# A macaron layer of two routed expert stages around a retention block: the first stage copies its input in DRAM and adds the bias later

**Profiler page.** The page is one execution under the profiler, slowest core; times in us unless marked ns, Lnnn a source line. Parts: engine busy times, 40 slices in busy tenths (PEclk is TensorE's granted clock), DMA queues, the critical chain, the costliest instruction groups (busy, mean ns, idle before and its releaser), DMA issues.

```text
span 2336.8 us, 57451 instructions
## 1 busy us (share of the span) xinstructions
PE 2152.2 (92%) x22468; PEld 1894.5 (81%) x22468; DVE 1347.5 (58%) x3307; ACT 1007.5 (43%) x2141; POOL 1151.5 (49%) x911
## 2 busy tenths in 40 slices
PE   6849999999999995999999999629999999999997
PEld 5839999999999995777777777529999999999996
DVE  7745555555555552578888887625555555555552
ACT  4433434444444442445555565324344444343442
POOL 5754787544444433223444343353878544444443
PEclk9999999999999998999999999759999999999999
DMA  9943555444444434012211111222545444444442
GB/s 319 177 109 46 92 86 91 96 99 81 99 81 99 81 73 110 28 39 75 74 41 57 68 65 57 92 97 44 87 92 83 106 81 99 81 99 81 99 82 28
DMA packets 129220, 203.92 MB, mean 87 GB/s; under 512 B 28656, under 2 KB 105328, under 8 KB 122864
## 3 DMA queue, kind: packets, MB, share of 16 engines
q0 software_dynamic: 57344, 67.42, 19.8%
q1 hardware_dynamic: 71696, 133.95, 19.0%
HBM read 132.36 MB, written 69.21 MB: 86 GB/s over the span
## 4 chain that ended last, share of the span: by engine, by line
PE 84%; DVE 6%; issue 3%; POOL 3%; DMA 2%; ACT 1%; POOLq 0%; SPq 0%; DVEq 0%; ACTq 0%
PE bank L593 30%; PE bank L604 30%; PE bank L676 10%; PE bank L764 3%; PE bank L582 2%; PE bank L797 2%; POOL slot_table L360 1%; PE bank L732 1%; PE bank L747 1%; PE bank L782 1%; PE bank L836 1%; DVE ln_st L1273 1%; PE bank L694 1%; DMA slot_table<-in_slots 1%; POOL ln_rs L353 1%
## 5 line engine op out<-in xcount | busy, mean ns | idle before, releaser
L1034 ACT ACTIVATE h<-bank 128x512 f32<-128x512 f32 x512 | 305.8, 597 | 854.0 <-PE bank L593 852.0
L1547 DVE CAST hh<-h 128x512 fp32r<-128x512 f32 x512 | 226.1, 442 | 690.7 <-ACT h L1034 686.7
L604 PE MATMUL bank<-w2h,hh 128*128 128x256 f32 x2048 | 582.0, 284 | 0.0
L604 PE MATMUL bank<-w2h,hl 128*128 128x256 f32 x2048 | 579.4, 283 | 0.0
L604 PE MATMUL bank<-w2l,hh 128*128 128x256 f32 x2048 | 579.2, 283 | 0.0
L389 POOL DMA_INDIRECT xe<-xn_rows,tab x256 | 274.6, 1073 | 284.6 <-issue 259.9
L604 PEld LDWEIGHTS bank<-w2h,hh 128*128 128x128 f32 x2048 | 390.9, 191 | 19.1
L593 PE MATMUL bank<-xh,w1h 128*128 128x512 f32 x1024 | 406.3, 397 | 0.0
L593 PE MATMUL bank<-xl,w1h 128*128 128x512 f32 x1024 | 405.6, 396 | 0.0
L604 PEld LDWEIGHTS bank<-w2l,hh 128*128 128x128 f32 x2048 | 391.2, 191 | 17.1
L593 PE MATMUL bank<-xh,w1l 128*128 128x512 f32 x1024 | 399.5, 390 | 0.0
(11 more groups left out here) (200 smaller groups left out, 3317.0 us busy)
## 6 DMA issues: line engine op xcount, KB each, us to landing
stg<-in_L_ffn_w SPq DMA_DIRECT2D x64, 1024.0 KB, 5.9
xa<-in_L_attn_x SPq DMA_DIRECT2D x8, 1024.0 KB, 14.1
xn_rows<-xa SPq DMA_DIRECT2D x8, 1024.0 KB, 28.1
xb<-acc SPq DMA_DIRECT2D x8, 1024.0 KB
xr<-acc SPq DMA_DIRECT2D x8, 1024.0 KB, 5.2
xn_rows<-xn_r SPq DMA_DIRECT2D x8, 1024.0 KB, 4.1
out_rows<-xr SPq DMA_DIRECT2D x8, 1024.0 KB, 4.6
slot_table<-pay,idx POOLq DMA_INDIRECT x256, 12.1
```

What stands on the lines that cost most here:

```text
L604: last = pe.matmul(o, a[:, fj, s], c[:, fj, :], start=(fj == 0 and n == 0 and t % 2 == 0), stop=(fj == FJ - 1 and n == 2), skip_group_chec ...
L1034: act.activation(h32[fj % 2][:], bank[fj % 2][:], ACT.Gelu_apprx_tanh).then_inc(f.gelu, 1)
L1547: dve.tensor_copy(hh[:, fj, :], h32[fj % 2][:]).then_inc(f.hh, 1)
```

**Timings so far.**

- median of 3 runs: 2343.85 us (2340.64 to 2346.76)
- profiled execution: 2339.01 us, its span 2336.8 us
- busy share of the span: PE 92%, PEld 81%, DVE 58%, POOL 49%, ACT 43%
- PE busy in 50 to 125 us (first stage): 59.90 of 75 us
- POOL busy in 50 to 125 us: 59.23 of 75 us
- DMA engines' busy share in 50 to 125 us: 1.04 to 1.06 by stretches of 25 us
- PE busy in 200 to 900 us (first expert stage): 700 of 700 us
- slot scatters L360: 256, mean 1054 ns on POOL, median 12.1 us from issue to landing
- accumulating scatters L404: 256, mean 1654 ns on POOL

**Task.**

```python
x = x + 0.5 * ffn(layernorm(x))          # first expert stage
x = x + attention(layernorm(x))          # retention with decay mask, gate, projection
x = x + 0.5 * ffn(layernorm(x))          # second expert stage

def ffn(x):
    scores = softmax(x @ router_w)
    weights, experts = top_k(scores, 2)
    out = 0
    for k in range(2):                    # each choice has its own slots, filled in token order
        y = dispatch(x, experts[:, k])    # gather <= 1024 tokens per expert, gelu(xe @ w1) @ w2, scatter
        out = out + y * weights[:, k][:, None]
    return out + bias
```

**Change tried.** The first stage no longer adds half the bias: SyncE copies the input to the accumulator from DRAM to DRAM. The bias is added by 64 indirect transfers of GpSimd, three behind each expert group from the ninth on; GpSimd's group loop of the first expert stage is written out for that. The rank products of batch b-1 and the exponents come behind the last logits of batch b, instead of behind the first logits. A row of the slot table is 64 bytes instead of 8. GpSimd waits for the first slot table only; the second is initialised at the end of the stage. In both expert stages the transposes of the second group stand behind the sixth up-projection of the first group instead of ahead of all.

```diff
-        slot_d = [nc.dram_tensor(f"slot_table{r}", [SLOTS, 2], fp32).ap() for r in range(2)]
+        slot_d = [nc.dram_tensor(f"slot_table{r}", [SLOTS, ROW], fp32).ap() for r in range(2)]
...
-            def biased_store(b):
-
-                sp.wait_ge(R[0].half, b + 1)
-                sp.dma_start(acc1_w[b, :, :, :], (xr, xb, xn_r)[b % 3][:]).then_inc((R[0].stored, R[0].stored1, R[0].stored2)[b % 3], 16)
+            def input_copy(b):
+
+                sp.dma_start(acc1_w[b, :, :, :], x_w[b, :, :, :]).then_inc(R[0].stored, 16)
...
+            for b in range(3, 6):
+                normal_store(b)
+                input_copy(b - 3)
+                input_copy(b)
             normal_store(6)
             normal_store(7)
+            input_copy(6)
+            input_copy(7)
+            sp.dma_start(slot_d[1], slots_in).then_inc(S0.slot1, 16)
...
             pool.wait_ge(S0.slot0, 16)
-            pool.wait_ge(S0.slot1, 16)
...
-                        in_=pay[:, b, n, :], in_offset=None, bounds_check=SLOTS - 1, oob_is_err=False)\
+                        in_=pay_rows[:, b, 2 * n:2 * n + ROW], in_offset=None, bounds_check=SLOTS - 1, oob_is_err=False)\
...
+                def biases(p, j):
+
+                    g = p * GE + j
+                    some = range(3 * (g - BIAS_GROUP), min(3 * (g - BIAS_GROUP) + 3, B * NT))
+                    if r == 0 and g >= BIAS_GROUP and some:
+                        held(pool, f.add, (g + 1) * GT * 16)
+                        for n in some:
+                            b, t = n // NT, n % NT
+                            pool.indirect_dma_start(
+                                out=acc1, out_offset=bass.IndirectOffsetOnAxis(ap=pay[:, b, t, 0:1].bitcast(u32), axis=0),
+                                in_=hbias[:], in_offset=None, compute_op=ALU.add,
+                                bounds_check=ROWS - 1, oob_is_err=True).then_inc(S0.biased, 16)
...
                         add(p, j, last and j == GE - 1)
+                        if r == 0:
+                            biases(p, j)
...
                     if j >= 1:
                         first_logits(b, j - 1)
-                    if b >= 1 and j == 1:
-                        first_counts(b - 1)
                 first_logits(b, NT // 2 - 1)
+                if b >= 1:
+                    first_counts(b - 1)
             first_counts(B - 1)
...
                 transposes(0, GT * 16, None)
-                transposes(1, GT * 16, KC)
                 pe.wait_ge(f.w1l, FJ)
                 pe.wait_ge(f.xl, KC)
                 for fj in range(FJ):
                     up(0, fj, None if fj < 2 else fj - 1)
+                    if fj == 5:
+                        transposes(1, GT * 16, KC)
...
-            def first_half(b):
-                if b >= 3:
-                    dve.wait_ge((R[0].stored, R[0].stored1, R[0].stored2)[b % 3], b // 3 * 16)
-                dve.tensor_tensor((xr, xb, xn_r)[b % 3][:], xa[:, b], hbias[:].unsqueeze(1).to_broadcast([P, NT, C]), ALU.add).then_inc(R[0].half, 1)
...
             for b in range(B):
                 if b + 2 < B:
                     first_stats(b + 2)
-                    first_half(b + 2)
+                if b == 0:
+                    norm_shift(R[0], ln0[1], 1)
                 first_choices(b)
                 first_places(b)
                 slot_entries(0, b)
...
+ROW = 16
+BIAS_GROUP = 8
```

More of the change, by code:

```diff
@@ L123, in macaron_kernel @@
         sel = sb("sel", [P, 8, RT])
-        pay = sb("pay", [P, B, RT, 2])
+        pay_rows = sb("pay", [P, B, 2 * RT + ROW - 2])
+        pay = pay_rows[:, :, 0:2 * RT].rearrange("p b (n w) -> p b n w", w=2)
         idx = sb("idx", [P, B, RT], u32)
-        tab = sb("tab", [P, GE, GT, 2])
+        tab = sb("tab", [P, GE, GT, ROW])
         with ExitStack() as mem:
@@ L163, in macaron_kernel @@
         nth = fill_numbers()
-        S0 = sems("setup", "const vec hvec rw zero acc_z out_z xn_z slot0 slot1 rope wraw wT wTh wTl bias memset base passed")
+        S0 = sems("setup", "const vec hvec rw zero acc_z out_z xn_z slot0 slot1 rope wraw wT wTh wTl bias biased memset base passed")
         X0 = [ctx.enter_context(nc.semaphore(f"first_x{b}")) for b in range(B)]
         RN = "lnst lnmv lnrv lnrs lnnm xn xnst exp link pay scat scat1 stored half "
-        R = [sems(f"route{r}", RN + ("trp xT xT_r sm sm_r cnt stored1 stored2", "x")[r]) for r in range(2)]
+        R = [sems(f"route{r}", RN + ("trp xT xT_r sm sm_r cnt", "x")[r]) for r in range(2)]
         F = [sems(f"ffn{r}", "w1raw w2raw w1h w1l w2h w2l tab0 tab1 tab2 tab3 xe0 xe1 xT xh xl up gelu hh hl down y add")
@@ L235, in attention_weights @@
                 sp.dma_start(wraw[:, 8:10, :], w_proj.rearrange("(j p) c -> p j c", p=P)).then_inc(S0.wraw, 16)
-            biased_store(0)
-            biased_store(1)
             sp.dma_start(slot_d[0], slots_in).then_inc(S0.slot0, 16)
-            sp.dma_start(slot_d[1], slots_in).then_inc(S0.slot1, 16)
-            biased_store(2)
             normal_store(0)
             attention_weights()
-            biased_store(3)
             normal_store(1)
             ffn_weights(0)
-            biased_store(4)
             normal_store(2)
             spare_rows()
[L250 to L255, removed]
+            for b in range(3, 6):
+                normal_store(b)
+                input_copy(b - 3)
+                input_copy(b)
             normal_store(6)
             normal_store(7)
+            input_copy(6)
+            input_copy(7)
+            sp.dma_start(slot_d[1], slots_in).then_inc(S0.slot1, 16)
             def ffn(r):
@@ L400, in add @@
                         held(pool, f.add, p * (GE * GT * 16) + j * GT * 16)
+                    elif r == 0:
+                        held(pool, R[0].stored, B * 16)
+                        held(pool, S0.bias, 1)
+                    if r == 0 and p * GE + j > BIAS_GROUP:
+                        held(pool, S0.biased, min(3 * (p * GE + j - BIAS_GROUP), B * NT) * 16)
                     for t in range(GT):
@@ L407, in add @@
                             bounds_check=ROWS - 1, oob_is_err=True).then_inc(f.add, 16)
[L410 to L414, removed]
+                if r == 1:
                     held(pool, R[1].stored, B * 16)
@@ L426, in pair @@
                         add(p, j, last and j == GE - 1)
+                        if r == 0:
+                            biases(p, j)
                         if late and late[j] is not None:
                             scatter(r, late[j], SECOND)
+                pair(0, False, (0, 1, 2, 3))
+                pair(1, False, (4, 5, 6, 7))
                 if r == 0:
-                    pair(0, False, (0, 1, 2, 3))
-                    pair(1, False, (4, 5, 6, 7))
-                else:
[L436 to L439, removed]
+                    for p in range(2, NP - 1):
+                        pair(p, False, None)
+                else:
+                    with pool.Fori(2, NP - 1) as p:
+                        pair(p, False, None)
                 pair(NP - 1, True, None)
@@ L512, in sequence @@
                 half_bias(b - 1, 1)
+            pool.wait_ge(S0.slot1, 16)
             for b in range(-1, B + 2):
@@ L844, in logits @@
                 if b == 0:
-                    pe.wait_ge(S0.base, 5)
+                    pe.wait_ge(S0.base, 6)
                 o, full = claim("logits", b, 0)
@@ L1003, in _ @@
                 act.wait_ge(R[0].lnnm, b + 1)
-                act.wait_ge(R[0].half, b + 1)
                 for j in range(NT // 2):
@@ L1009, in _ @@
                         first_evac(b, j - 1)
-                    if b >= 1 and j == 1:
-                        exponents(R[0], b - 1)
                 first_evac(b, NT // 2 - 1)
+                if b >= 1:
+                    exponents(R[0], b - 1)
             exponents(R[0], B - 1)
@@ L1056, in ffn @@
                     high1(fj)
-                split_x(0, 1)
                 act.wait_ge(f.w2raw, 16)
@@ L1060, in ffn @@
                     high2(fj)
-                split_x(1, 2)
+                split_x(0, 1)
                 for fj in range(FJ):
                     gelu(0, fj, fj + 1, None if fj < 2 else fj - 1)
+                    if fj == 5:
+                        split_x(1, 2)
                 def pair(p, last):
@@ L1480, in start_route @@
                 if r == 0:
+                    dve.memset(pay_rows[:, :, 2 * RT:], 0.0).then_inc(S0.base, 1)
                     for k in range(TOPK):
                         dve.tensor_copy(pay[:, :, k * NT:(k + 1) * NT, 0].bitcast(u32), K_["ids"].rearrange("p (b t) -> p b t", b=B)).then_inc(S0.base, 1)
-                dve.wait_ge(S0.base, (3, 6)[r])
+                dve.wait_ge(S0.base, (4, 7)[r])
                 if r == 0:
@@ L1501, in _ @@
             dve.tensor_scalar(hbias[:], hbias[:], 0.5, None, ALU.mult).then_inc(S0.bias, 1)
-            dve.wait_ge(S0.bias, 1)
-            first_half(0)
-            norm_shift(R[0], ln0[0], 0)
```

(12 more changed lines are left out.)

**Outcome.** Run time stayed within half a per cent, up by 0.15%.

The changed kernel took 2348.54 us (median of 34 runs, 2342.60 to 2359.03), the kernel before 2345.50 us in as many (2338.55 to 2350.84): ratio 1.0015, 95% interval 1.0008 to 1.0022. It is slower by 2 to 5 us. In a later set of runs, beside 2339.81 us of the kernel before, it took 2349.68 us: 1.0045 (1.0031 to 1.0060). The sign is the same, the size is not: the changed kernel differs by 1 us between the two sets, the kernel before by 6. The profiled execution of after took 2352.01 us, its span 2350.0 us.

What follows compares the result with a forecast made beforehand. Expert groups were taken as TensorE-bound and unchanged, so the stages' start times count: last scatter about 10 us later, minus 7 for landing, minus 5.6 for the second tile, about minus 2 to 3; forecast 2342 us, range 2329 to 2355.

Steps and rivals of the forecast that it cites:

- no longer waiting for the second gathered tile: Start of both expert stages: first up-projection skips a 3.2 us wait, perhaps 2.8 us in each stage, minus 5.6 us.
- scatters that land sooner: Ahead of both expert stages: 64-byte rows let the last scatter land in about 4 us, not 7.69; minus 7 us.
- forecast sum of 2 to 3 us gained: Whole kernel: last scatter about 10 us later, against minus 7 and minus 5.6; about minus 2 to 3 us, no change.
- GpSimd sets the pace of the first stage: Before the first expert stage: 13.71 us per batch, one scatter stretched to 2.57 us against mean 1.05, half bias taken as cause.
- one serial loop of 14.8 us: First stage: moved rank products chain the batches, 14.8 us each, 1.1 us longer; about 6 us over six batches.
- The last scatter was forecast about 10 us later: End of first stage: 6 us from six batches, another 6 from batch 6's scatters after the last logits, 2 given back.
- The 2 us that an earlier start was to give back: First stage: the earlier start gives back 2 us against the two delays of 6 us.
- The bias additions, which could have cost 22 us: First expert stage: 64 additions in GpSimd's queue; passing the group's 23.4 us by 1 us for 22 groups gives about 2364 us.

**Why the prediction was wrong.**

The main cause of the outcome is the place of the rank products. They were moved behind all logits of the next batch, while the shift that ScalarE's normalising of batch b+2 waits for is still written after batch b has been placed, and placing needs the rank products of b. With them put back and all else changed, the kernel took 2327.12 us, 0.9954 of the kernel before, where the whole change has 1.0015 in 34 runs and 1.0045 in six later ones: a difference of 14 to 21 us, and 22.2 us at the first up-projection of the trace. With them alone moved in the kernel before, the ratio was 1.0057. Everything else in the change, taken together, is a gain, and this one part spends it all.

The prediction had this loop and very nearly its length. What it got wrong are savings that it set against the loop: 5.6 us from no longer waiting for the second gathered tile, which came to nothing, and half of the 7 us from scatters that land sooner, which it also counted in the second expert stage, where there was no such wait.

The forecast was 2342 us: the median fell inside the range, at 2348.54 us, but on the other side of the kernel before. Inside a range 26 us wide that confirms little, as the forecast sum of 2 to 3 us gained compares with 5.7 us lost by the measured terms below. Point by point:

- **GpSimd sets the pace of the first stage, and the half bias stretches its work: right.** Before, the first two powers on GpSimd took 3.80 and 3.51 us, each with VectorE's addition of the half bias (2.29 and 2.28 us) running; without that addition they took 1.67 and 1.64 us. With the rank products put back, the batch interval was 11.87 us instead of 13.71.
- **The batches become one serial loop of 14.8 us: right.** Measured: 14.67 us, in links of 2.12, 0.20, 1.15, 10.14 and 1.05 us. The last scatter was forecast about 10 us later and came 8.18 us later. The 2 us that an earlier start was to give back were not there at the first scatter, issued at 37.14 us after 35.35: it already waits for the moved rank products, and with these put back it was issued at 31.46.
- **The last scatter lands 3.7 us sooner ahead of each expert stage, 7 in all: right for the first, this step failed for the second.** The 4 us assumed for a landing with rows of 64 bytes rested on no row. The first stage went from 7.77 to 2.20 us, more than forecast. The second had no such wait: 2.10 us from last scatter to table load before (1553.98 to 1556.08), 2.09 after. The row of the first stage was carried to the second, whose own row was not read. Nor is the row size the whole reason: with rows of 8 bytes in the changed kernel it was still 3.72 us, and with the rank products alone moved, rows of 8 bytes and the half-bias stores in place, 4.14 us. With the first stage as before, a second trace had 5.94 us instead of 7.77. So the row size is worth 1.5 us in the changed kernel, the slower stage by itself 1.8 to 3.6, and the rest is not told apart from the spread between executions.
- **The first up-projection no longer waits for the second gathered tile, 2.8 us in each stage, 5.6 in all: this step failed.** The wait of 3.2 us did go. But the same edit put the low parts of the down weights ahead of the split of the gathered rows, which waits for the gather; their staging buffer came free early, and the next 1 MB of down weights was loaded together with the first gather: 9.68 us from gather to transposes instead of 6.98. From table load to first up-projection it stayed 16.24 us (16.25 before), in the second stage 16.22 (16.33). With that load held back, the 9.68 us were 6.97 again, and from table load to first up-projection it was 13.53 and 13.66 us: the term was right in size, and what failed is that it left out what the same edit sets free. And the moved transposes, 1.04 us (at 172.49 us of the trace), now stand inside the up-projections, where before they ran ahead of the first one: with the reordering alone it is 1.15 us more from the first up-projection to retention. With this reordering alone the kernel before took 2340.16 us, 1.0004 of itself (0.9993 to 1.0015).
- **The bias additions, which could have cost 22 us, cost nearly nothing: right.** The first expert stage grew by 1.3 us in the profiled pair and by 1.9 to 2.5 us in the four other traces with the additions; 1.15 of it came with the reordered tiles alone. The 64 additions take 1.65 us each on GpSimd, which waited besides for the adds before them to land, but TensorE was busy in 700 of the 700 us from 200 to 900 us, as before.

With the measured terms the sum is 8.2 for the last scatter, less 5.6 for the landing, 0 for the second tile, 1.3 in the first expert stage, and in the second 0.1 less and 1.9 more: 5.7 us slower, between the 3 us of the 34 runs and the 10 us of the later six.

What stays open is the rest of that spread. In the profiled pair retention took 623.63 us before and 631.11 after, from its first normalised tile to the next slot table; in another profiled execution of the change it took 628.04. The granted clock of TensorE, 1.00 before throughout 1000 to 1020 us, fell there after the change (stretch, PE busy, granted clock, share of the DMA engines, GB/s):

```profile
1004.00:1008.00 4.00, 2.03 (x41) 1.00 0.40 164
...
1012.00:1016.00 4.00, 4.00 (x27) 0.53 0.00 0
```

TensorE had been busy for only half of the stretch ahead of the fall, and 0.53 is near the lower of its two levels (1.2 GHz of 2.4). But before the change it was as idle in the same place (2.24 of 4 us) and kept 1.00. The traces of all runs add this: the dip goes with the place of the rank products. In the five traces with these moved, that of the kernel before with them alone moved among them, the granted clock over 1000 to 1020 us was 0.83 to 0.91 and retention took 625.2 to 631.1 us; in the three with them in place it was 1.00 (also over 980 to 1000 us, which answers to it in the trace with the rank products put back, some 20 us earlier throughout), and retention took 623.0 to 623.6. Nothing in retention itself differs between the kernel before and the one with them alone moved; retention begins at 934.75 us or later in the five and at 932.45 or earlier in the three. With one trace of each run, why a later start should bring the dip is not shown, nor how often it comes in the runs that were only timed.

**What to carry to other kernels.**

Moving work "behind the next batch" to keep one engine from waiting is safe only if nothing that the next batch needs comes after it on another engine: follow the result through every consumer until the chain returns to the engine where it began, and add up the links. When a wait is taken away from the front of a queue, look at what the instructions that move up will release, because a freed buffer starts a transfer, and it may start beside the one that is being waited for. Read a saving from each stage's own rows: the same code in a second stage may never have had the wait.

**What the runs showed of the hardware that was not expected.**

- How soon 128-row scatters land hung on the size of a row and, with small rows, on what the stage did besides. From the last scatter to the table load, with rows of 64 bytes, it was 2.20 us at an interval of 14.67 us and still 2.25 at 11.87 (122.69 to 124.94). With rows of 8 bytes it was 7.77 and 5.94 us in two traces of the first stage as it was before (interval 13.71 us), 4.14 with the rank products moved (14.67 us), and 3.72 at 14.67 us without half-bias stores. The effect of the row size at a fast pace was not measured by itself.
- One load of 1 MB beside the first gather of four 128-row transfers made the gather 2.7 us later, in both stages (9.68 and 9.63 us instead of 6.98 and 7.06). Over all eight traces it was 8.92 to 9.68 us in the ten stages with the load beside the gather and 6.93 to 7.10 in the six without. The Trainium skill, "DMA: Bandwidth & Descriptors", section "SWDGE vs HWDGE vs iDMA", says that each DMA engine goes round between its queues, and that transfers of GpSimd and of the other engines sit in different ones. The traces agree with sharing of that kind: with the load held back it was 6.97 us. No run tells this from another way of sharing.
- An addition on VectorE of two operands in SBUF held up GpSimd for as long as it ran: 3.80 us for a power that takes 1.67 alone, 2.57 us for a scatter that takes 0.97. The Trainium skill, "SBUF — State Buffer", section "SBUF: two separate sides", calls the pair of ports that the two engines share "an exclusive lock, not a bandwidth split"; the 3.80 us agree with it, as 1.67 plus most of the 2.29 us of the addition.
